# Attention in groups of four key heads, with the scaling two units behind the search

## What was changed

- The 32 new keys' probabilities of four units are copied next to each other by ScalarE (`copy_new`, in front of the exponential), transposed once for the group (`transpose_new`) and copied out of PSUM once. The new values are loaded four times, each copy on other partitions, so that the product over the 128 rows picks a unit's own 32.
- A PSUM bank holds the outputs of four units, and VectorE copies them out at once.
- The value product comes four units behind the transposes (`MIX_LAG`) with four buffers `probs_t`, and behind the scores in TensorE's order. The scaling (`norm`) comes two units behind the search, not one.
- The new keys stand in one slot of the key buffer, not in two: 544 keys are split, not 576. There is one mask buffer.
- The sync engine reads four page numbers at a time, and places the stores and the new values between the page loads.
- The gather of the values is issued at another step of GpSimd's loop (step 8 of a sequence's 8, not step 4).

```diff
-        "k": [sb(f"k_pages{n}", [P, NPP + 2, HK, PSIZE]) for n in range(2)],
+        "k": [sb(f"k_pages{n}", [P, NPP + 1, HK, PSIZE]) for n in range(2)],
...
-        pt = [sb(f"probs_t{n}", [P, KCH, P]) for n in range(2)]
-        o = [sb(f"o_t{n}", [P, HK, P]) for n in range(2)]
+        pnew = [sb(f"probs_new{n}", [P, GROUP, SEQ]) for n in range(2)]
+        pt = [sb(f"probs_t{n}", [P, KCH, P]) for n in range(MIX_LAG)]
+        o = [sb(f"o_t{n}", [P, GROUP, P]) for n in range(2)]
...
+                def load_v_new(b, n):
+                    by_head = lambda v: v.rearrange("s (g r d) -> s g r d", g=HALVES, r=GROUP)
+                    for r in range(GROUP):
+                        sp.dma_start(by_head(vn[n][r * SEQ:r * SEQ + SEQ, :])[:, :, r, :],
+                                     by_head(s["v"][bass.ds(b * SEQ, SEQ), :])[:, :, r, :]).then_inc(vn_in[n], 16)
...
+                def values(b, n):
+                    if late(b, 3):
+                        sp.wait_ge(pv_done, (b - 2) * HK)
+                    load_v_new(b - 1, 1 - n)
+
+                def step(b, n):
+                    if late(b, 2):
+                        sp.wait_ge(k_lo_done, (b - 1) * HK)
+                        sp.wait_ge(q_lo_done, (b - 1) * HK)
+                    load_new(sp, s, kv, b, n)
+                    if late(b, 3):
+                        store(b - 3, 0)
+                    pages(b, n, 0, 4)
+                    if late(b, 3):
+                        store(b - 3, 1)
+                    values(b, n)
+                    pages(b, n, 4, 4)
+                    pages(b, n, 8, 4)
...
             def _(pool):
-                        if at == OUT_LAG - 1:
+                        if at == HK - 1:
...
             def _(pe):
-                    nc.tensor.transpose(ps[0:SEQ, (6 + b) * BANK:(6 + b) * BANK + P], src[:, NEW:NEW + SEQ], ident)\
-                      .then_inc(pt_done, 1)
+                def transpose_new(it, j):
+                    g = j // GROUP
+                    pe.wait_ge(pnew_done, it * UNITS + j + 1)
+                    wait(pe, o_done, it * GROUPS + g - 1)
+                    nc.tensor.transpose(mix_bank(g, 0), pnew[g % 2][:, :, :].rearrange("p r k -> p (r k)"), ident)\
+                      .then_inc(pn_done, 1)
...
                     for j in range(UNITS):
                         transposes(it, j)
-                        if j >= 1:
-                            mix(it, j - 1)
+                        ahead(scores, it, j, AHEAD, last)
+                        if j % GROUP == GROUP - 1:
+                            transpose_new(it, j)
+                        if j >= MIX_LAG:
+                            mix(it, j - MIX_LAG)
                         elif not first:
-                            mix(it - 1, UNITS - 1)
-                        ahead(scores, it, j, AHEAD, last)
+                            mix(it - 1, j - MIX_LAG + UNITS)
...
             def _(act):
-                    wait(act, pv_done, u - 1)
-                    nc.scalar.activation(pt[b][:, :, :].rearrange("p c x -> p (c x)"), bank(ps, 4 + b), ACT.Copy)
-                    nc.scalar.activation(pn[b][0:SEQ, :], ps[0:SEQ, (6 + b) * BANK:(6 + b) * BANK + P], ACT.Copy)\
+                    wait(act, pv_done, u + 1 - MIX_LAG)
+                    nc.scalar.activation(pt[j % MIX_LAG][:, :, :].rearrange("p c x -> p (c x)"), bank(ps, 4 + b), ACT.Copy)\
                       .then_inc(pt_out, 1)
+                    if j % GROUP == GROUP - 1:
+                        g = j // GROUP
+                        act.wait_ge(pn_done, it * GROUPS + g + 1)
+                        wait(act, pv_done, (it * GROUPS + g - 1) * GROUP)
+                        nc.scalar.activation(pn[g % 2][:, :], mix_bank(g, 0), ACT.Copy).then_inc(pn_out, 1)
+
+                def copy_new(it, j):
+                    act.wait_ge(prob_done, it * UNITS + j + 1)
+                    if j % GROUP == 0:
+                        wait(act, pn_done, it * GROUPS + j // GROUP - 1)
+                    src = pr[j % PROBS][:, :].rearrange("p (g x) -> p g x", g=2)[:, :, 0:KHALF]
+                    nc.scalar.activation(pnew[j // GROUP % 2][:, j % GROUP, :].rearrange("p (g x) -> p g x", g=2), src,
+                                         ACT.Copy).then_inc(pnew_done, 1)
...
                         ahead(split_k, it, j, K_AHEAD, last)
-                        if j >= 2:
-                            copy_out(it, j - 2)
-                        elif not first:
-                            copy_out(it - 1, j - 2 + UNITS)
+                        behind = (it, j - NORM_LAG) if j >= NORM_LAG else None if first else (it - 1, j - NORM_LAG + UNITS)
+                        if behind:
+                            copy_new(*behind)
                         act.wait_ge(low_done, u + 1)
                         p = pr[j % PROBS]
                         nc.scalar.activation(p[:, :], p[:, :], ACT.Exp, bias=low[b][:, 0:1], scale=-1.0,
                                              accum_out=tot[b][:, :]).then_inc(exp_done, 1)
+                        if behind:
+                            copy_out(*behind)
...
             def _(dve):
-                        if at(OUT_LAG):
-                            out(*at(OUT_LAG))
+                        if at(NORM_LAG):
+                            inverse(*at(NORM_LAG))
                         ahead(rest_k, it, j, K_REST, last)
-                        if at(1):
-                            inverse(*at(1))
...
                         dve.wait_ge(qk_done, u + 1)
                         wait(dve, pt_done, u + 1 - PROBS)
-                        if at(1):
-                            norm(*at(1))
+                        wait(dve, pnew_done, u + 1 - PROBS)
+                        if at(NORM_LAG):
+                            norm(*at(NORM_LAG))
+                        if at(OUT_LAG) and (j - OUT_LAG) % GROUP == GROUP - 1:
+                            out(at(OUT_LAG)[0], at(OUT_LAG)[1] // GROUP)
                         lowest(it, j)
```

More of the change, by code:

```diff
@@ L190, in load_new, with page_numbers, load_page @@
     sp.dma_start(kv["q"][n][:, :, :], s["q"][:, :, bass.ds(b * P, P)].rearrange("k d x -> d k x")).then_inc(kv["k_in"][n], 16)
[L191 to L198, removed]
+    sp.dma_start(kv["k"][n][:, 0, :, :].rearrange("d h k -> d (h k)"),
+                 s["k"][bass.ds(b, 1), :, :].rearrange("o d x -> d (o x)")).then_inc(kv["k_in"][n], 16)
+def page_numbers(nc, kv, b, j, count):
+    _, pages = nc.values_load_multi_w_load_instructions(kv["tab"][0:1, bass.ds(b * NPP + j, count)],
+                                                        engines=[mybir.EngineType.SP], min_val=0, max_val=PAGES - 1)
+    return pages
+def load_page(sp, a, kv, page, n, j):
     sp.dma_start(kv["k"][n][:, j + 1, :, :].rearrange("d h k -> d (h k)"),
@@ L360, in _ @@
                             load_new(sp, s, kv, b, b)
-                        for j in range((i - 1) * BY_STEP, min(i * BY_STEP, KLOAD)):
-                            if j >= 0:
-                                load_page(sp, a, t, kv, b, b, j)
+                        if i > 0:
+                            j = (i - 1) * BY_STEP
+                            for m, page in enumerate(page_numbers(nc, kv, b, j, min(BY_STEP, KLOAD - j))):
+                                load_page(sp, a, kv, page, b, j + m)
                 assert steps + LATE <= 2 * TILES
@@ L671, in attend @@
         sb = lambda name, shape, dt=F32: ctx.enter_context(nc.sbuf_tensor(name, shape, dt))
+        GROUP = 4
         PROBS = 4
+        MIX_LAG = 4
         kg, q = kv["k"], kv["q"]
@@ L675, in attend @@
         vn, pn = kv["vn"], kv["pn"]
-        mask = [sb(f"mask{n}", [P, KEYS]) for n in range(2)]
+        mask = sb("mask", [P, KEYS])
         RING = 4
-        k_hi = [sb(f"k_hi{n}", [P, NPP + 2, PSIZE], F32R) for n in range(RING)]
-        k_lo = [sb(f"k_lo{n}", [P, NPP + 2, PSIZE], F32R) for n in range(RING)]
+        k_hi = [sb(f"k_hi{n}", [P, NPP + 1, PSIZE], F32R) for n in range(RING)]
+        k_lo = [sb(f"k_lo{n}", [P, NPP + 1, PSIZE], F32R) for n in range(RING)]
         q_hi = [sb(f"q_hi{n}", [P, P], F32R) for n in range(RING)]
@@ L697, in attend @@
         pt_done, pt_out, pv_done, o_done = sem("pt_done"), sem("pt_out"), sem("pv_done"), sem("o_done")
-        K_DMAS = KLOAD + 3
+        pnew_done, pn_done, pn_out = sem("pnew_done"), sem("pn_done"), sem("pn_out")
+        K_DMAS = KLOAD + 2
         UNITS = 2 * HK
@@ L702, in attend @@
         AHEAD = 3
-        OUT_LAG = 4
+        GROUPS = UNITS // GROUP
+        HALVES = HK // GROUP
+        OUT_LAG = MIX_LAG + 4
+        NORM_LAG = 2
         K_AHEAD, K_REST, Q_AHEAD = 3, 2, 4
@@ L710, in score_banks, with mix_bank @@
             return two.rearrange("p (g x) -> p g x", g=2)[:, :, 0:WIDE]
-        CHUNK = [c // CPH * (WIDE + KHALF) + c % CPH * P for c in range(KCH)]
-        NEW = WIDE - KHALF
+        def mix_bank(g, r=None):
+            at = (6 + g % 2) * BANK
```

(97 more changed lines are left out.)

## The computation

```python
kc = k_cache[block_table].reshape(bsz, L, HK, D)          # L = 16 * 32
k_all = jnp.concatenate([kc, k], axis=1)
v_all = jnp.concatenate([vc, v], axis=1)
k_all = jnp.repeat(k_all, rep, axis=2)                    # 4 query heads to a key head
v_all = jnp.repeat(v_all, rep, axis=2)
scores = jnp.einsum('bqhd,bkhd->bhqk', q, k_all) * SCALE
scores = jnp.where(valid[:, None, None, :], scores, -1e+30)
probs = jax.nn.softmax(scores, axis=-1)
o = jnp.einsum('bhqk,bkhd->bqhd', probs, v_all)
```

## The kernel as it stood

| | |
|---|---|
| median of 3 runs | 1488.84 us (1485.4 to 1496.37) |
| profiled execution, its span | 1480.36 us, 1478.5 us |
| PE busy | 1416.2 us (96%) |
| DVE busy | 1027.6 us (70%) |
| ACT busy | 910.6 us (62%) |
| POOL busy | 835.0 us (56%) |
| DMA | 284.94 MB, mean 193 GB/s |
| page transposes (L835), 1024 | 154.3 us, 273 ns each |
| value product with the cached keys (L850), 2048 | 272.3 us, 276 ns each |
| exponential (L901), 256 | 192.0 us, idle before it 113.4 us |

### Profiler output for the unedited kernel

How to read it: one execution, slowest core, us unless ns; L and a number is a source line. 1 busy time by engine, 2 the same in 40 slices (tenths; PEclk the granted TensorE clock), 3 DMA queues, 4 the chain that set the end, 5 groups by cost and what they waited for, 6 DMA issues and landing times. The chain is left out here.

```text
span 1478.5 us, 31791 instructions
## 1 busy us (share of the span) xinstructions
PE 1416.2 (96%) x9184; PEld 1260.8 (85%) x9184; DVE 1027.6 (70%) x2332; ACT 910.6 (62%) x2166; POOL 835.0 (56%) x1127
## 2 busy tenths in 40 slices
PE   5999999998999999999999999989999899999998
PEld 3878888878999999999999999978888678878886
DVE  8999999618999999989999998963332233253323
ACT  5878888737888888878888887862332133232321
POOL 6656565556787777777778777736000244553400
PEclk9999999999999999999999999999999999999999
DMA  5223224387888988889888888948320322363221
GB/s 169 86 86 143 113 113 171 105 303 233 275 290 290 285 280 273 273 266 292 272 280 274 279 285 283 312 162 326 140 116 0 130 88 96 100 201 112 97 58 50
DMA packets 194527, 284.94 MB, mean 193 GB/s; under 512 B 17441, under 2 KB 153377, under 8 KB 188962
## 3 DMA queue, kind: packets, MB, share of 16 engines
q1 hardware_dynamic: 163490, 184.27, 38.2%
q0 software_dynamic: 30976, 99.90, 20.0%
HBM read 240.06 MB, written 44.04 MB: 192 GB/s over the span
## 5 line engine op out<-in xcount | busy, mean ns | idle before, releaser
L850 PE MATMUL ps<-probs_t,v_pages 128*128 128x128 f32 x2048 | 272.3, 276 | 4.3 <-ACT probs_new_t L887 2.4
L901 ACT ACTIVATE probs<-probs,low 128x544 f32<-128x544 f32 x256 | 192.0, 750 | 113.4 <-DVE low L945 110.5
L850 PEld LDWEIGHTS ps<-probs_t,v_pages 128*128 128x128 f32 x2048 | 250.0, 193 | 8.3 <-ACT probs_new_t L887 2.7
L938 DVE TENSOR_TENSOR k_lo<-k_pages,k_hi 128x576 fp32r<-128x576 f32 x256 | 198.2, 775 | 44.2 <-ACT k_hi L878 44.2
L121 PE MATMUL ps<-k_hi,q_lo 128*128 128x272 f32 x512 | 171.3, 335 | 16.7 <-DVE k_lo L938 7.8
L945 DVE CUSTOM_DVE_ANT_0 probs<-ps,mask 128x544 f32<-128x544 f32 x256 | 182.8, 714 | 0.0
L932 DVE TENSOR_SCALAR probs<-probs,inv 128x544 f32<-128x544 f32 x256 | 149.8, 585 | 38.1 <-PE ps L123 4.3
L878 ACT ACTIVATE k_hi<-k_pages 128x576 fp32r<-128x576 f32 x256 | 170.6, 667 | 5.2 <-DMA k_pages<-in_k_pages 4.4
L121 PE MATMUL ps<-w_qkv_hi,x_lo 128*128 128x512 f32 x384 | 159.7, 416 | 9.2 <-POOL w_qkv_lo L606 8.4
L223 POOL DMA_INDIRECT v_pages<-in_v_rows,v_rows_now x128 | 130.6, 1020 | 58.5 <-issue 31.9
L210 POOL DMA_INDIRECT k_pages<-in_k_pages,k_rows_now x128 | 130.4, 1019 | 55.1 <-issue 29.3
(11 more groups left out here) (135 smaller groups left out, 3282.4 us busy)
## 6 DMA issues: line engine op xcount, KB each, us to landing
k_pages<-in_k_pages SPq DMA_DIRECT2D x384, 128.0 KB
q_scratch<-k_pages SPq DMA_DIRECT2D x8, 2048.0 KB, 7.3
q<-q_scratch SPq DMA_DIRECT2D x32, 512.0 KB
o_scratch<-o_t SPq DMA_DIRECT2D x32, 512.0 KB
o_in<-o_scratch SPq DMA_DIRECT2D x16, 1024.0 KB, 8.8
w_qkv<-in_w_qkv SPq DMA_DIRECT2D x11, 1024.0 KB, 8.8
w_gu<-in_w_gu SPq DMA_DIRECT2D x22, 512.0 KB, 3.6
k_pages<-k_scratch SPq DMA_DIRECT2D x64, 128.0 KB
```

The costliest lines, as they stand in the source:

```text
L850: nc.tensor.matmul(dst, vg[n][:, c, h * D:h * D + D], pt[b][:, c, :], start=(c == 0), stop=False)
L901: nc.scalar.activation(p[:, :], p[:, :], ACT.Exp, bias=low[b][:, 0:1], scale=-1.0, accum_out=tot[b][:, :]).then_inc(exp_done, 1)
L938: nc.vector.tensor_tensor(k_lo[j % RING][:, :, :], kg[n][:, :, h, :], k_hi[j % RING][:, :, :], ALU.subtract)\
```

## Measured

New time over old: 1.0582, so slower.

The changed kernel takes 1573.09 us (median of 4 runs, 1572.53 to 1573.82) against 1487.16 us before: 1.0582 times as long, 95% interval 1.0558 to 1.0605, or 86 us more.

A forecast was written before the change was run, and what follows sets the result against it. The prediction took TensorE to bound the attention stage: 21 us saved, less 13 us for the copy's new wait and 3 us for trailing value products, leaves 5 us gained. It forecast 1484 us, range 1462 to 1508.

The forecast's parts named there:

- The stage is bound by TensorE, the saving is all on the path: Attention stage: TensorE busy 39.45 of 40 us, so its saving counts fully; work saved on VectorE and ScalarE does not.
- The saving of 21 us on TensorE: New-key transposes in attention: three of four leave TensorE, 0.11 us each, over 256 units, 21 us gained.
- The price of the copy's new wait, 13 us: ScalarE's copy of page transposes: TensorE waits 0.2 us before a group's new-key transpose, 64 times, 13 us lost.
- The way to slower that I named: Each sequence's first key split waits 1 us for late pages: 32 us lost, 1516 us; chance slower over 1%, 0.29.

## Looking back

### Why the prediction was wrong

The forecast was 1484 us, no change; measured were 1573 us. **The main cause: the change closes two new waits around a stage in which TensorE and GpSimd were both already full, and each of them alone makes a sequence longer than the 20.3 us of the kernel before (21.6 and 22.4 us).** The copy of the transposed probabilities waits for a value product that TensorE issues last, in a chain of 5.3 us for two units (a unit is one key head of a sequence, a sequence has eight); and the key pages, loaded behind a store and the new values, come late for GpSimd. The first was removed with eight buffers in place of four for the transposed probabilities, the second with the pages loaded ahead of the stores and four output buffers. With both removed, and GpSimd relieved by copying the row numbers of its gathers one step earlier, the kernel took 1475 us; from there the first put back alone gave 1530 us, the second alone 1543 us. In the prediction's sum the first stood at 13 us and the second at nothing; alone they cost 55 and 68 us. Removing only one from the changed kernel left 1571 us (the copy's wait) and 1584 us (the pages, where the stores then came late).

- **"The stage is bound by TensorE, the saving is all on the path": the step that failed first.** TensorE was full (39.45 of 40 us), but so was GpSimd, which the prediction passes over; its busy time was 31.71 of 40. In the trace of the kernel before it waited almost only for itself, in 560 us (waits, GpSimd's own queue, whole answer):

```profile
POOL v_pages L223 <- issue: 28.6, 84, 1.8
POOL k_pages L210 <- issue: 24.7, 81, 0.3
POOL v_pages L223 <- POOL v_rows_now L218: 22.8, 28, 0.8
POOL k_pages L210 <- POOL k_rows_now L205: 21.8, 27, 0.8
POOL q_hi L785 <- PE ps L123: 3.5, 3, 2.2
```

  Only 3.5 us are another engine's. The rest are gaps between its own gathers (0.3 us) and waits for its own index copies, those of a gather's row numbers (0.8 us): part of its work, though not counted as busy. The Trainium skill, "Perfetto Trace Analysis", section "Identifying the Most-Contended Engine", names the engine with the highest occupancy as the one to optimize first, and judges TensorE by its share of peak work and by the busy share of its weight loads (38.77 of 40 us here). In this case the engine with a busy share of 79% had hardly more room than the one with 97% (weight loads) or 99% (matmuls), so the measurement decides.
- **The saving of 21 us on TensorE** was for the most part not to be had: with both waits opened and GpSimd relieved, the kernel was 8 us faster than before (1475.1 against 1483.2), and with GpSimd not relieved 50 us slower (1532 us).
- **The price of the copy's new wait, 13 us: the mechanism was seen, its reach was not.** I followed the copy only to the transpose of a group's new keys. TensorE did wait there, 19.1 us in all in the changed kernel. But the key split stands behind the same copy on ScalarE, the key rest and the scaling behind the split on VectorE, and the transposes of the unit after next behind the scaling: a closed chain, 21.6 us a sequence with only this wait put back, which cost 55 us and not 13.
- **The way to slower that I named, late key pages at 1 us for each sequence beyond the gain (1516 us), was a right mechanism, on the wrong engine and too small.** GpSimd, not ScalarE's key split, waited longest: about 3 us in most sequences, 72 us for pages and scores in 560. Its query splits wait for all of a sequence's loads together, though they read only the queries, and being full it did not make up for a wait: 3.0 us on top of the 20.0 us of an undisturbed sequence before make the 23.0 us of the changed kernel. With only this order put back, about 18 us passed from a sequence's first load until its last page load was issued, against 12 us with the pages first, and the next loads into the same buffers wait for GpSimd's last query split. The order alone cost 68 us; I gave a slower time a chance of 0.29.
- **Not in the prediction at all: GpSimd got slower at the same work.** With both waits opened its instructions took 17.2 to 17.5 us a sequence against 15.7 to 16.0, in part because they fell beside VectorE's operations in another way: the copy of the key rows' numbers took 0.75 us beside the key rest, 0.19 us ahead of it. In the changed kernel itself this is hardly seen (its mean is 0.20 us there, 0.18 before); it counts once both waits are opened. The Trainium skill, "GPSIMD Engine Reference", section "Specifications", says that GpSimd shares its SBUF interfaces with VectorE and names VectorE instructions with two SBUF inputs as a source of contention; the key rest is one, and the trace agrees for this copy. Covering GpSimd's waits for its index copies, 1.6 us a sequence, took that kernel from 1532 to 1475 us.

That the kernel before was bound by GpSimd alone is not so either: with the row numbers copied one step earlier there, its undisturbed sequences took 19.9 us against 20.0, and the whole kernel was 1% slower, with key pages that came late in a few places, for a reason that stays open.

### What to carry to other kernels

An engine's free time is slack only where it waits for another engine: take gaps that are its own (between gathers, for its own semaphores) as work before calling an engine off the path. When a wait is moved, follow not only the consumer of that buffer but everything behind it in the same engine's order, until the chain either leaves the loop or closes; a closed chain is priced by its length over the units that it spans. And when taking away a suspect changes nothing, another limit of equal length may stand behind it: open all of them first, and then put each back alone.

### What was not expected of the hardware

With both waits opened and GpSimd not relieved, a gap of 1.84 us of TensorE was followed by some 4 us at a lower granted clock (0.52, then 0.63), so a gap cost more than its length: 23.0 us for a sequence with the lower clock, 21.3 us for the next without. Not every gap did this: the 21.3 us sequences had one of 1.7 us and stayed at 1.00. The Trainium skill, "TensorE: Matmul & The Clock Gate", section "What's actually happening", says that the clock follows how busy TensorE has been recently; the rows agree in that it fell behind a gap. The changed kernel with eight buffers for the transposed probabilities alone may have gained nothing (1571 us) partly for this, which no run separates: there the gaps were up to 3.1 us and the mean clock in the stage 0.94, against 1.00 in the changed kernel, whose waits are spread over many short ones.
